# Source numbers of an edge group: spread by TensorE transposes into PSUM, or loaded as copied rows

## What was changed

The load of the source rows (each row lies 16 times in DRAM, and is spread to 128 partitions by the DMA) is gone, and with it its SBUF buffer, and the queue's wait for `same`. In its place TensorE transposes, in step g, the four columns of group g's source numbers (one number per partition, read 128 times along the row) into PSUM bank 4 or 5, which the first part leaves unused. VectorE's comparison reads that bank in the next step. The semaphore of the edge loads now counts 16 per group, as only the attributes are left on it.

```diff
-            def load_srow(g):
-                sp.dma_start(srow[:, g % 2, :], src_rows[g, :, :].unsqueeze(1)
-                             .to_broadcast((COPIES, 128 // COPIES, EG))).then_inc(s_la[g % 2], 16)
...
             for g in range(2):
                 load_attr(g)
-                load_srow(g)
...
                 sp.wait_ge(s_G, g - 1)
                 load_attr(g)
-                sp.wait_ge(s_same, g - 1)
-                load_srow(g)
...
                         if u == 0:
-                            dve.wait_ge(s_la[pm], 32 * (m // 2 + 1))
+                            dve.wait_ge(s_srow, m + 1)
                         for j in ((3,), (2, 1), (0,), ())[u]:
                             last = nc.vector.scalar_tensor_tensor(
-                                out=same_block(pm, j, 0, j + 1), in0=srow[:, pm, 0:(j + 1) * 128],
+                                out=same_block(pm, j, 0, j + 1), in0=ps[:, 4 + pm, 0:(j + 1) * 128],
...
-                        pe.wait_ge(s_la[pm], 32 * (m // 2 + 1))
+                        pe.wait_ge(s_la[pm], 16 * (m // 2 + 1))
...
+                    if front and u == 2:
+
+                        if g == 0:
+                            pe.wait_ge(s_cdve, 1)
+                        if g >= 2:
+                            pe.wait_ge(s_same, g - 1)
+                        for j in range(ET):
+                            last = nc.tensor.transpose(ps[:, 4 + p, j * 128:(j + 1) * 128],
+                                                       src_f[:, j, g:g + 1].to_broadcast((128, 128)), ident[:, :])
+                        last.then_inc(s_srow, 1)
```

More of the change, by code:

```diff
@@ L31, with gnn_kernel @@
 EPS = 1e-5
-def gnn_kernel(nc, x, x_cols, src_rows, src_cols, dst_cols, attr_cols, w_k2f, w_i, b_i, w_j, b_j, w_res1, b_res1, w_res2, b_res2,
+def gnn_kernel(nc, x, x_cols, src_cols, dst_cols, attr_cols, w_k2f, w_i, b_i, w_j, b_j, w_res1, b_res1, w_res2, b_res2,
                w_out, b_out, u, out):
@@ L56, in gnn_kernel @@
     UNITS = PAIR // HALF
-    EGROUPS, COPIES, EG = src_rows.shape
+    EG = 512
     ET = EG // 128
-    assert EG == 512 and EGROUPS <= 64 and EGROUPS == PAIRS
+    EGROUPS = src_cols.shape[2]
+    assert EGROUPS <= 64 and EGROUPS == PAIRS
     GATHERED = 22
@@ L130, in gnn_kernel @@
         xe_own = sb("xe_own", [128, 8, ET * F])
-        srow = sb("srow", [128, 2, EG], i32)
         ee = sb("ee", [128, 2, EG])
@@ L207, in gnn_kernel @@
         s_px = sem("edge_pxj_ready")
+        s_srow = sem("edge_source_rows_ready")
         s_same = sem("edge_same_ready")
@@ L1256, in _ @@
                     output(PAIRS - 1, q, h)
-_INS = ['x', 'x_cols', 'src_rows', 'src_cols', 'dst_cols', 'attr_cols', 'L0_gnn_W_k2f', 'L0_gnn_W_i', 'L0_gnn_b_i',
+_INS = ['x', 'x_cols', 'src_cols', 'dst_cols', 'attr_cols', 'L0_gnn_W_k2f', 'L0_gnn_W_i', 'L0_gnn_b_i',
         'L0_gnn_W_j', 'L0_gnn_b_j', 'L0_gnn_W_res1', 'L0_gnn_b_res1', 'L0_gnn_W_res2', 'L0_gnn_b_res2',
@@ L1278, in lay_out @@
     attr = _np.concatenate([attr, _np.zeros((missing, k), attr.dtype)]).reshape(groups, 128, 2, 2, k)
-    rows = src.transpose(0, 2, 1).reshape(groups, 1, 512)
     return dict(
@@ L1282, in lay_out @@
         x_cols=atoms.transpose(4, 0, 1, 3, 2).reshape(f, pairs, 2, 1024),
-        src_rows=_np.repeat(rows, 16, axis=1),
         src_cols=src.transpose(1, 2, 0),
```

## The computation

```python
ssp = lambda v: softplus(v) - log(2)
xa = ssp(x)
g = rbf @ W_k2f                                  # 25000 x 128
xi = ssp(xa @ W_i + b_i)                         # 100000 x 128
xj_feat = ssp(xa @ W_j + b_j)
pxj = g * xj_feat[idx_j]
xj = segment_sum(pxj, idx_i, num_segments=100000)
m = xi + xj
for l in range(3):
    y = ssp(m)
    m = m + (ssp(y @ W_res1[l] + b_res1[l]) @ W_res2[l] + b_res2[l])
m = ssp(m)
return layernorm(x + u * x + (m @ W_out + b_out))
```

## Where the time went without the edit

| | us |
|---|---|
| profiled execution, its own time | 2242.39 |
| its span in the profile | 2240.7 |
| first scatter starts | 210.24 |
| last scatter instruction starts | 753.47 |
| TensorE busy | 1953.6 (87%) |
| VectorE busy | 1694.7 (76%) |
| ScalarE busy | 1974.3 (88%) |
| GpSimd busy | 1710.8 (76%) |

### Its profile

How to read it: one execution, slowest core, us unless ns; L and a number is a source line. 1 busy time by engine, 2 the same in 40 slices (tenths; PEclk the granted TensorE clock), 3 DMA queues, 4 the chain that set the end, 5 groups by cost and what they waited for, 6 DMA issues and landing times.

```text
span 2240.7 us, 37202 instructions
## 1 busy us (share of the span) xinstructions
PE 1953.6 (87%) x8805; PEld 1171.1 (52%) x8805; DVE 1694.7 (76%) x4268; ACT 1974.3 (88%) x3734; POOL 1710.8 (76%) x1845
## 2 busy tenths in 40 slices
PE   5467888888860499999999999999999999999997
PEld 4356787877750144444444444444444444444443
DVE  5357888888860288888888888888888888888887
ACT  6457888989950499999999999999999999999997
POOL 7773777777656456668888888888888888888886
PEclk9678999999985699999999999999999999999998
DMA  9998898989873223333333344333343443333432
GB/s 343 410 405 312 246 256 242 252 243 251 251 194 28 52 94 112 112 112 113 130 140 147 143 150 150 141 124 130 139 148 142 150 150 141 127 128 138 149 141 75
DMA packets 140776, 387.20 MB, mean 173 GB/s; under 512 B 19680, under 2 KB 53216, under 8 KB 135584
## 3 DMA queue, kind: packets, MB, share of 16 engines
q1 hardware_dynamic: 97536, 317.70, 40.1%
q0 software_dynamic: 34496, 25.72, 7.1%
q10 hardware_dynamic: 8672, 42.93, 4.7%
HBM read 228.73 MB, written 157.55 MB: 172 GB/s over the span
## 4 chain that ended last, share of the span: by engine, by line
ACT 46%; issue 16%; POOL 1%; PE 1%; ACTq 1%; DMA 1%; DVE 0%; POOLq 0%; DVEq 0%; SPq 0%
ACT e L688 28%; ACT t L699 19%; PE ps L1199 1%; ACTq L686 1%; POOL message_sums L477 0%; DMA xi_nat<-atom_layer_results 0%; POOL z L531 0%; PE ps L1208 0%; ACTq L703 0%; PE ps L1181 0%; DMA message_sums<-comb,rows 0%; POOL rstd L520 0%; DMA xj_nat<-message_sums 0%; POOL x_ring L494 0%; POOL xj_nat L510 0%
## 5 line engine op out<-in xcount | busy, mean ns | idle before, releaser
L1199 PE MATMUL ps<-ug,w 128*128 128x512 f32 x2352 | 1145.1, 609 | 13.2 <-DVE ug L942 0.2
L942 DVE SCALAR_TENSOR_TENSOR ug<-t,ps 128x512 f32<-128x512 f32 x1176 | 772.5, 684 | 297.1 <-ACT t L699 281.5
L688 ACT ACTIVATE e<-ps 128x512 f32<-128x512 f32 x1372 | 785.1, 623 | 111.1 <-PE ps L1181 110.9
L1199 PEld LDWEIGHTS ps<-ug,w 128*128 128x128 f32 x2352 | 396.4, 188 | 569.1 <-DVE ug L942 480.3
L699 ACT ACTIVATE t<-e,expb 128x512 f32<-128x512 f32 x686 | 512.8, 755 | 1.6
L699 ACT ACTIVATE t<-e 128x512 f32<-128x512 f32 x686 | 450.9, 657 | 1.5
L477 POOL DMA_INDIRECT message_sums<-comb,rows x196 | 316.3, 1614 | 148.2 <-issue 147.6
L531 POOL TENSOR_SCALAR z<-z,rstd,shift 128x128 f32<-128x128 f32 x768 | 332.4, 455 | 20.3 <-POOL shift L526 20.3
L494 POOL TENSOR_TENSOR x_ring<-x_ring,u 128x1024 f32<-128x1024 f32 x98 | 230.4, 2380 | 93.7 <-DMA x_ring<-in_x_dram 93.7
L510 POOL TENSOR_TENSOR xj_nat<-xj_nat,xi_nat 128x1024 f32<-128x1024 f32 x78 | 184.7, 2368 | 141.4 <-DMA xi_nat<-atom_layer_results 141.4
L501 POOL TENSOR_TENSOR x_ring<-x_ring,brow 128x1024 f32<-128x1024 f32 x98 | 231.4, 2394 | 0.0
(11 more groups left out here) (117 smaller groups left out, 2246.5 us busy)
## 6 DMA issues: line engine op xcount, KB each, us to landing
x_ring<-in_x_cols_dram SPq DMA_DIRECT2D x98, 512.0 KB, 5.5
x_ring<-in_x_dram SPq DMA_DIRECT2D x98, 512.0 KB, 5.9
xj_nat<-message_sums SPq DMA_DIRECT2D x98, 512.0 KB, 4.0
out_dram<-z SPq DMA_DIRECT2D x96, 512.0 KB, 2.7
message_sums<-start_rows ACTq DMA_DIRECT2D x40, 1024.0 KB
atom_layer_results<-z SPq DMA_DIRECT2D x78, 512.0 KB, 7.1
xi_nat<-atom_layer_results SPq DMA_DIRECT2D x78, 512.0 KB, 5.6
srow<-in_src_rows_dram SPq DMA_DIRECT2D x49, 256.0 KB
```

Of the source, the lines that this page charges most:

```text
L688: nc.scalar.activation(e[:, q, h * HALF:(h + 1) * HALF], ps[:, bank(s, q) + h, :], ACT.Exp, **kw).then_inc(s_exp, 1)
L942: nc.vector.scalar_tensor_tensor(out=target[:, q, half], in0=t[:, q, half], scalar=CAP, in1=ps[:, lo + h, :], op0=ALU.min, op1=ALU.max).th ...
L1199: nc.tensor.matmul(ps[:, bank(s, q) + h, :], w, ug[:, q, h * HALF:(h + 1) * HALF], start=bool(s % 2) and apart(s, q, h), stop=True, skip_g ...
```

## Expected

DMA was taken to bound the kernel up to about 210 us, then GpSimd's chain of scatters, each group waiting for the landing before. Sum: 2242.8 - 7.8 - 7 = 2228 us, range 2217 to 2239.

## On the chip

The changed kernel takes 2218.08 us (median of 4 runs, 2216.13 to 2223.9). Beside it the kernel before took 2242.74 us; the ratio is 0.99, with a 95% interval of 0.9887 to 0.9913. The gain is 24.7 us; 2218.08 lies inside the forecast range of 2217 to 2239 us, 1.1 us from its fast end.

A forecast was written before the change was run, and what follows sets the result against it.

The forecast's parts named there:

- The first term: Ahead of the first scatter: twelve removed loads, 3.15 MB at 405 GB/s of a full DMA, save 7.8 us.
- The second term: Chain of GpSimd's scatters after 210 us: shorter wait before each group, 0.15 to 0.3 us each, 5 to 10 us.
- the strongest way to a slower end: First part: TensorE's in-order stream is the chain, adding 49 times 0.60 us, ending at 2264 us; chance of slower 0.05.

## Afterwards

### Why the prediction was right, and which term was too small

**The main cause is the DMA work of the load that was removed.** With the 256 KB load of copied rows put back into the changed kernel, read by nothing and waited for by no compute engine, the time was 2243.68 us, as against 2242.74 before the change and 2218.08 after it. With half of the load it was 2231.05 us, in the middle.

**The range held, but only just.** The forecast gain was 14.8 us, 7.8 ahead of the first scatter and 7 in the chain of scatters; the measured one is 24.7 us, and 2218.08 us lies 1.1 us inside the range of 2217 to 2239.

**The first term, 7.8 us ahead of the first scatter, had the right size, but its working is not confirmed.** It took the 3.15 MB of the twelve loads issued by then at 405 GB/s. The first scatter moved from 210.24 to 202.42 us, and with the loads put back for groups 0 to 11 alone it stood at 210.89 us. That kernel took 2223.44 us in its profiled execution, 7.0 us above the changed one's, though 11.6 us more by the medians. But with half of each load put back the first scatter still stood at 210.09 us, where the bytes would put it near 206. In all profiled executions it started at 210.09 to 211.06 us with any early load and at 200.72 to 204.06 us with none. And the changed kernel's DMA engines are not full at the end of this stage: their share is 0.23 from 196 to 200 us. What moved is the last of the ten steps' stores, for which the first scatter waits: it was issued at 203.0 us before and at 189.3 us after. That the term agrees to a tenth is luck in part; what sets the start of the scatters stays open.

**That the waits were worth nothing was right, the place where they would turn up only in part.** The forecast let VectorE's 71.2 us of waiting for the rows turn up as TensorE waiting for the attribute load. TensorE had waited there before, for 62.5 us, and waits 50.3 now; it is VectorE that waits 51.3 us for TensorE, where it waited 5.3. With the load put back and none of VectorE's old wait, the time was that of before.

**The second term was mis-sized.** The forecast gave the chain of scatters 5 to 10 us, 0.15 to 0.3 us a group. The first 38 groups gained 22.1 us, 0.58 us each (11.56 us apart before, 10.98 after); the last ten distances lost 1.9 us of it, which leaves 20.2 us. Of the 0.58 us, 0.52 us is the gap from the end of a group's fourth scatter instruction to the next group's first, which fell from 4.14 to 3.62 us, and 0.07 us the scatter instructions. The step that failed was to scale the wait in front of a group by the load's share of the bytes, 9%: over groups 1 to 33 that wait fell from 1.50 to 1.00 us, by a third.

The load stood at the tail of a burst in which the engines are full until shortly before the next group's scatter, some 10 us with it and 9 us without, so its length in DMA time is the nearer measure. An estimate of that length comes from the page: the queue's share fell from 40.1% of 2240.7 us to 38.6% of 2214.7 us, 43.7 us for 49 loads, about 0.89 us each. Some two thirds of that appeared in each cycle. Going by the load's time in a full burst, and not by its part of the bytes, would have given up to 0.89 us a group. That the rest is lost where the two gathers, and not the landing, hold the next scatter back is likely (the wait is at 0.3 us in 7 of 33 groups) but not shown.

The Trainium skill (DMA: Bandwidth & Descriptors, section "Queues, rings and completion order") says that each DMA engine serves the queues in turn, a packet at a time. The trace fits this, as far as it goes: before the change, where no gathers stand between two groups, the gap is 3.96 us over the five gaps beside the atom transfers (those after groups 33 to 37) and 2.65 us over the ten after them, when little else moves. That the turns are by packet no run here shows.

**The faster chain is not a consequence of the earlier start.** With the early loads alone put back, the scatters began as late as before and then came at 10.86 and 11.25 us (groups 0 to 11, and 12 to 32), close to the changed kernel's 10.86 and 11.13; with the late loads alone, at the old place, they began at 200.92 us and came at 11.42 and 11.67 us, those of before.

**That the transposes cost little was right, and the strongest way to a slower end did not come about.** It had TensorE's stream as the chain, with 49 times 0.60 us on top and 2264 us in the end. With every transpose done twice the kernel took 2221.14 us (2214.24 to 2224.15), not told apart from 2218.08 (2216.13 to 2223.9). VectorE's comparison kept its length, as forecast: 743 ns for 128x512 from PSUM, 747 ns before.

**What stays open**, beside the first term, is what a load costs at another place of the burst. With the loads of groups 12 to 48 put at its head, ahead of the atom loads, the kernel took 2273.62 us, 1.5 us a load, where the same loads at the tail took 2232.88, 0.4 us a load. So the bytes alone do not set the price; at the head the load lands after 3.3 us with the atom loads behind it. Whether a load in the idle end of the cycle would be free is not known.

### What to carry to other kernels

Where a chain waits for a transfer to land while another queue's burst fills the DMA engines, count a removed load by its time in the full burst, not by its share of the bytes: here 256 KB per group were 9% of the traffic and took a third of the wait ahead of each group's scatters. A row that must be on all partitions and is already in SBUF as a column can be spread by TensorE into idle PSUM banks for 0.60 us per 512 numbers, here at no cost that could be told from the spread between executions. When a load must stay, try its place in the queue as well as its size: ahead of the loads that the next step needs it cost more than three times what it cost behind them.

### What the runs showed of the hardware that was not expected

An increment of a semaphore that stands in GpSimd's program after an indirect DMA did not wait for it: a load that waits for it on another queue was issued at 202.66 us, and the gather ahead of the increment started at 209.34 us, 6.7 us later. The Trainium skill (Advanced Engine Details and Errata, section "Sequencer Loop") says that the sequencer pushes engine instructions into a queue and can read on; the trace agrees, by these 6.7 us.

Each half load, of 64 rows from 8 copies, put 72 packets on its queue (94008 less 90480, over 49 loads), and each full load 144 (97536 less 90480): 64 and 8, 128 and 16. The Trainium skill (DMA: Bandwidth & Descriptors, section "Why a DMA increments its semaphore by 16 and not by 1") says that the outermost sizes of the two sides set the number of engines, one counting descriptor each; the packets agree with 8 engines for the half and 16 for the full load. By that, halving the load halves the engines at work and not the work of each, which may be why the first scatter came as late with half of it (210.09 us) as with all of it (211.06); no run shows it. The time came to half all the same, 13.0 of 25.6 us.
